# Subtraction and addition of the rotary units moved to GpSimd, with two sets of product tiles

### Which function is being tuned?

```python
q_lat = hidden_states @ Wq_down.T + bq_down        # 2048 -> 512
kv_lat = hidden_states @ Wkv_down.T + bkv_down
q_half = q_lat @ Wq_up.T + bq_up                   # 512 -> 1024
q = concatenate([q_half, rotary(q_half, cos, sin)], -1)
k_half = kv_lat @ Wk_up.T + bk_up
k = concatenate([k_half, rotary(k_half, cos, sin)], -1)
v = kv_lat @ Wv_up.T + bv_up
# rotary: x1, x2 = halves of x;  [x1*cos - x2*sin, x1*sin + x2*cos]
scores = q @ k.T / sqrt(128);  x = x + softmax(scores) @ v @ Wo.T + bo
x = x + moe(rmsnorm(layernorm(x)))                 # 8 experts, top 2, one shared expert
```

### What does the change do?

GpSimd does the subtraction and the addition of each unit once its four products are there; VectorE goes on to the next unit. `rsc` becomes two sets of four tiles, used in turn, and VectorE waits for the rotation two units back instead of the last one. GpSimd begins five bf16 copies ahead of the units, eight between them (one after every third), and five behind them; before it began all 18 in one row.

```diff
--- before.py
+++ after.py
@@ -209,7 +209,8 @@
         self.cos = [sb(f"cos{c}", S, F32, 131328 + c * 8192) for c in range(2)]
         self.sin = [sb(f"sin{c}", S, F32, 147712 + c * 8192) for c in range(2)]
         self.ang = sb("ang", 1024, F32, TAIL)
-        self.rsc = [sb(f"rsc{i}", 512, F32, TAIL + i * 2048 if i < 2 else 65664 + (i - 2) * 2048) for i in range(4)]
+        rsc_at = (TAIL, TAIL + 2048, 65664, 67712), (208192, 210240, 212288, 214336)
+        self.rsc = [[sb(f"rsc{i}_{k}", 512, F32, rsc_at[i][k]) for k in range(4)] for i in range(2)]
         self.kv_latT = [sb(f"kv_latT{m}", S, BF16, 168448 + m * 4096) for m in range(4)]
         self.W5 = sb("W5", 4 * H, BF16, 184832)
         self.rtmp = sb("rtmp", 1024, F32, 201216)
@@ -392,8 +393,22 @@
             kind, a, x = unit_at(W_BF[i])
             e.dma_start(out=d["w_bf"][i], in_=d["wgu"][a, x] if kind == "gu" else d["wdn"][a, x]).then_inc(self.pre_sem[i % 3], 16)
 
+        def rotated(u):
+            b, j = divmod(u, 4)
+            out, col = (self.q_h, b * 512) if b < 2 else (self.K_h, (b - 2) * 512)
+            rsc = self.rsc[u % 2]
+            e.wait_ge(self.rope_rd, u + 1)
+            e.tensor_sub(out[8 + j][:, col:col + 512], rsc[0][:, :], rsc[2][:, :]).then_inc(self.rope_done, 1)
+            e.tensor_add(out[12 + j][:, col:col + 512], rsc[1][:, :], rsc[3][:, :]).then_inc(self.rope_done, 1)
+
         e.wait_ge(self.xln_ready, 14)
-        for i in range(18):
+        for i in range(5):
+            to_bf16(i)
+        for u in range(24):
+            rotated(u)
+            if u % 3 == 2:
+                to_bf16(5 + u // 3)
+        for i in range(13, 18):
             to_bf16(i)
         e.wait_ge(self.va_out, 16)
         e.wait_ge(self.vd_out, 48)
@@ -799,7 +814,7 @@
 
         for u in range(24):
             b, j = divmod(u, 4)
-            out, bias, col = (self.q_h, self.bqup, b * 512) if b < 2 else (self.K_h, self.bkup, (b - 2) * 512)
+            bias, col = (self.bqup, b * 512) if b < 2 else (self.bkup, (b - 2) * 512)
             w = slice(col, col + 512)
             c_t, s_t = self.cos[j % 2][:, w], self.sin[j % 2][:, w]
             xa, xb = (self.bank(u % 2 * 2 + k) for k in range(2))
@@ -809,16 +824,14 @@
             if j == 0 and b >= 1:
                 block_max(b - 1)
             e.wait_ge(self.sq_ready, 2 * u + 1)
-            if u >= 1:
-                e.wait_ge(self.rope_done, 2 * u)
-            e.scalar_tensor_tensor(self.rsc[0][:, :], xa, ba, c_t, ALU.add, ALU.mult)
-            e.scalar_tensor_tensor(self.rsc[1][:, :], xa, ba, s_t, ALU.add, ALU.mult)
+            if u >= 2:
+                e.wait_ge(self.rope_done, 2 * (u - 1))
+            rsc = self.rsc[u % 2]
+            e.scalar_tensor_tensor(rsc[0][:, :], xa, ba, c_t, ALU.add, ALU.mult)
+            e.scalar_tensor_tensor(rsc[1][:, :], xa, ba, s_t, ALU.add, ALU.mult)
             e.wait_ge(self.sq_ready, 2 * u + 2)
-            e.scalar_tensor_tensor(self.rsc[2][:, :], xb, bb, s_t, ALU.add, ALU.mult)
-            e.scalar_tensor_tensor(self.rsc[3][:, :], xb, bb, c_t, ALU.add, ALU.mult).then_inc(self.rope_rd, 1)
-            e.wait_ge(self.rope_rd, u + 1)
-            e.tensor_sub(out[8 + j][:, w], self.rsc[0][:, :], self.rsc[2][:, :]).then_inc(self.rope_done, 1)
-            e.tensor_add(out[12 + j][:, w], self.rsc[1][:, :], self.rsc[3][:, :]).then_inc(self.rope_done, 1)
+            e.scalar_tensor_tensor(rsc[2][:, :], xb, bb, s_t, ALU.add, ALU.mult)
+            e.scalar_tensor_tensor(rsc[3][:, :], xb, bb, c_t, ALU.add, ALU.mult).then_inc(self.rope_rd, 1)
         block_max(5)
         e.wait_ge(self.rope_done, 48)
         for i in range(2):
```

### What does the profiler show before the change?

The page is one execution under the profiler, slowest core; times in us unless marked ns, Lnnn a source line. Parts: engine busy times, 40 slices in busy tenths (PEclk is TensorE's granted clock), DMA queues, the critical chain, the costliest instruction groups (busy, mean ns, idle before and its releaser), DMA issues.

```text
span 1609.8 us, 30131 instructions; the slowest of 8 cores (1589.4 to 1609.8 us)
## 1 busy us (share of the span) xinstructions
PE 1395.3 (87%) x9725; PEld 811.5 (50%) x9725; DVE 515.5 (32%) x1051; ACT 602.0 (37%) x848; POOL 232.8 (14%) x346
## 2 busy tenths in 40 slices
PE   1888876998899988999799899999999999977782
PEld 1444222455556655444334597777777764433331
DVE  5673599711111111455220132111111110131224
ACT  4554765087889985223200142111111112211120
POOL 2000000000000000000040100000000004464563
PEclk9999899999999999999899999999999999999896
DMA  9978999489999999545869899899999999999987
GB/s 231 221 168 98 115 108 111 59 92 116 109 106 184 163 128 110 165 157 153 166 153 208 172 165 202 168 185 197 183 196 187 238 303 306 287 292 301 273 259 234
DMA packets 61114, 292.40 MB, mean 182 GB/s; under 512 B 12080, under 2 KB 16176, under 8 KB 41520
## 3 DMA queue, kind: packets, MB, share of 16 engines
q0 software_dynamic: 39088, 182.39, 69.0%
q1 hardware_dynamic: 18576, 96.48, 18.7%
q10 hardware_dynamic: 3312, 11.61, 2.0%
HBM read 376.82 MB, written 97.55 MB: 295 GB/s over the span
## 4 chain that ended last, share of the span: by engine, by line
PE 66%; DMA 14%; issue 7%; DVE 6%; ACT 3%; POOL 2%; DVEq 0%; another core or an unknown queue 0%; ACTq 0%; SPq 0%; POOLq 0%
PE PS L1287 22%; PE PS L1121 8%; PE PS L1237 7%; PE PS L1141 7%; PE PS L1171 7%; DMA eo<-eo_st,eid 4%; PE PS L1034 4%; PE PS L1083 4%; DMA ring<-w_bf 3%; DMA g<-eo 2%; DMA out<-bt 2%; DMA ring<-wgu 2%; DMA x_in<-x_full 1%; ACT A_T L674 1%; PE PS L1298 1%
## 5 line engine op out<-in xcount | busy, mean ns | idle before, releaser
L1287 PE MATMUL PS<-ring,hTs 128*128 x2944 | 368.1, 271 | 7.2 <-DMA ring<-wgu 2.1
L1287 PEld LDWEIGHTS PS<-ring,hTs 128*128 128x128 bf16 x2944 | 281.7, 96 | 84.0 <-issue 22.3
L674 ACT ACTIVATE A_T<-PS,ebias 128x1024 bf16<-128x1024 f32 x256 | 263.9, 1113 | 79.7 <-PE PS L1121 78.6
L1141 PE MATMUL PS<-V,A_T 128*128 128x129 bf16 x2048 | 165.6, 224 | 20.5 <-issue 20.1
L1141 PEld LDWEIGHTS PS<-V,A_T 128*128 128x128 bf16 x2048 | 139.3, 100 | 85.4 <-issue 35.3
L1287 PE MATMUL PS<-ring,a_sp 128*128 x644 | 157.2, 385 | 17.7 <-DMA ring<-w_bf 16.8
L731 ACT ACTIVATE sg<-PS 128x128 f32<-128x128 f32 x184 | 51.1, 278 | 314.7 <-PE PS L1287 314.6
L1121 PE MATMUL PS<-q,K 128*128 128x512 bf16 x512 | 157.0, 388 | 10.2 <-issue 5.3
L991 DVE TENSOR_TENSOR at<-sg,PS 128x128 bf16<-128x128 f32 x184 | 53.0, 288 | 320.6 <-ACT sg L731 319.0
L745 ACT ACTIVATE eo_st<-PS 128x512 f32<-128x512 f32 x92 | 54.7, 597 | 203.9 <-DMA eo<-eo_st,eid 144.2
L1237 PE MATMUL PS<-hT,ring 128*128 128x512 bf16 x512 | 117.6, 392 | 4.5 <-issue 3.7
(11 more groups left out here) (197 smaller groups left out, 1293.8 us busy)
## 6 DMA issues: line engine op xcount, KB each, us to landing
ring<-wgu POOLq DMA_DIRECT2D x52, 1024.0 KB, 19.2
ring<-w_bf SPq DMA_DIRECT2D x44, 1024.0 KB, 20.0
w_bf<-wdn POOLq DMA_DIRECT2D x32, 1024.0 KB, 28.5
x_in<-x_full SPq DMA_DIRECT2D x16, 1024.0 KB, 10.6
g<-eo POOLq DMA_DIRECT2D x64, 256.0 KB
w_bf<-wgu POOLq DMA_DIRECT2D x12, 1024.0 KB, 28.1
x_t<-x_full SPq DMA_DIRECT2D x8, 1024.0 KB, 6.0
WoT<-woT POOLq DMA_DIRECT2D x1, 8192.0 KB, 62.4
```

The lines of the kernel that those rows point to most:

```text
L674: e.activation(self.A_T[:, third], self.PS[:, half], AF.Exp, bias=self.ebias[:, 0:1], scale=SCL).then_inc(self.exp_out, 1)
L1141: ins = e.matmul(self.PS[:, o0:o0 + 129], self.A_T[:, a0:a0 + P], V[:, v0:v0 + 129], start=False, stop=(kc == 15 and qc % 2 == 1))
L1287: ins = e.matmul(out, stat, self.ring_bytes[:, bass.ds(at + first, 2 * width)].bitcast(BF16), **flags)
```

### How fast was the old version?

| | |
|---|---|
| measured, median of three | 1603.41 us |
| profiled execution, its own time | 1611.45 us |
| span in the profile (slowest core) | 1609.8 us |
| busy: TensorE / VectorE / ScalarE / GpSimd | 1395.3 / 515.5 / 602.0 / 232.8 us |
| TensorE clock granted, slowest core | 0.958 |
| window 210 to 270 us (60 us, key units): TensorE / VectorE / ScalarE busy | 35.7 / 57.3 / 34.6 us |
| window 285 to 315 us (30 us, values): TensorE / VectorE busy | 29.6 / 23.4 us |

### What did the forecast say?

VectorE was taken to pace the 16 key units, then a loop through two PSUM pairs at 3.3 us a unit. A gain of 16 us, less under 1 us given back, went with a forecast of 1588 us, range 1581 to 1600.

### Faster or slower?

The kernel now needs 1.1% less time.

The kernel took 1588.26 us, median of six runs, against 1603.74 us before, also of six: ratio 0.989, 95% interval 0.986 to 0.992, which is 12.8 to 22.5 us off 1603.74. The profiled execution took 1587.12 us. Every ratio and range here leaves out runs in which one die was disturbed (one of these six, at 1686.12 us, without which the median is 1587.12 us); of the kernel with two sets in the experiments two runs of four remain, too few for an interval.

A forecast was written before the change was run, and what follows sets the result against it.

The forecast's parts named there:

- Main cause: In the 16 key units VectorE sets the pace; taking its subtraction and addition off removes about 1.4 us a unit.
- The first eight units bring nothing: In the first eight rotated units, 5.17 us apart, TensorE runs without a gap, so a lighter VectorE brings nothing.
- What binds next: In the key units, the loop through two PSUM pairs binds after the change: 6.55 us for two units, 3.3 us each.
- the first hand-over: In the loop through two PSUM pairs, last multiply to the matmuls of the unit after next: 0.4 us.
- The sum: Over the key units, 16 x (4.31 - 3.3) = 16 us gained, with under 1 us given back.
- GpSimd hides: In the key units, GpSimd's subtraction and addition take at most 3.0 us for the pair, hidden in 3.3 us.
- the bound of 1.5 us: For one GpSimd addition: 0.5 us per stream of 512, at most 1.5 us with two reads and a write.
- The strongest way to the other side: GpSimd additions of 2.5 us pace key units at some 5.2 us: 14 us more, 1617 us; slower overall given 0.09.
- The end of the units: After the units, VectorE waits for GpSimd before its constant columns, which gives back under 1 us.
- keeps its length: The value stage behind the units keeps its length and only moves forward.

### Why was the prediction right?

**Main cause.** The prediction said that VectorE paced the 16 key units and that taking its subtraction and addition, about 1.4 us a unit, off it would bring 16 us. That is what happened: VectorE, busy for 61.8 of the 64.6 us of the key units before, was busy for 42.5 of 48.1 us after; the units went from 4.31 to 3.21 us apart, 16.5 us over 15 intervals, and the kernel from 1603.74 to 1588.26 us. With the second set of product tiles but the arithmetic left on VectorE, a unit took 4.17 us, the stage from the first query product to the first matmul of the scores 153.4 us against 154.5 us before, and the kernel 1606.4 and 1606.7 us in its two runs; with the copies of expert weights alone moved the stage took 154.5 us and the kernel 1603.65 us. Neither explains the 137.4 us that the stage takes after the change.

**The first eight units bring nothing.** The prediction said so because TensorE has no gap there. Right: they start 5.17 us apart in both traces, with TensorE busy for 35.6 of 36.2 us in both.

**What binds next.** The prediction put the next limit at a loop: last product, matmuls of the unit after next, first square, four products; 6.55 us for two units. The trace after shows 6.40 us in the turn read here: 0.25 us from the product's end to the matmuls, 1.89 us of them, 0.10 us to ScalarE, 1.26 us until its first square is out, 0.17 us to VectorE, 2.73 us of products. The one term off by more than 0.03 us was the first hand-over, 0.25 and not 0.4 us. The prediction read it from one unit of the trace before (0.40 us); of the 14 key units whose matmuls waited there, 12 began them 0.25 or 0.26 us after the product's end. With a third pair of PSUM banks the units came down to 2.85 us though GpSimd's operations took as long as before, so it was this loop; the kernel took 1583.8 us, which the runs do not part from the change.

**The sum.** Its closeness is in part luck. The prediction counted 16 x (4.31 - 3.3) = 16 us for the units and gave back under 1 us. With the 15 intervals that the units have it would have been 15.2 us; 16.5 us came, as the loop was shorter than forecast; 0.8 us went back; and 1.4 us came from the value stage, where the prediction had nothing.

**GpSimd hides.** Right, inside the bound of 1.5 us that the prediction gave an addition: 1.27 us, the second begun 1.23 us after the first. The Trainium skill, GPSIMD Engine Reference, section Elementwise, has 4497 ns for 2048 elements; its quarter, 1.12 us, is an estimate below the 1.27 us of the trace. GpSimd's work hides because of the second set: with one set of product tiles the same operations made a key unit 5.46 us and the kernel 1629.3 us. The strongest way to the other side, an addition of 2.5 us that lets GpSimd pace the units, did not come.

**No contention.** The last of VectorE's four products took 742 ns on the median beside GpSimd's additions, and 741 ns before:

```profile
L818 DVE SCALAR_TENSOR_TENSOR rsc<-PS,bkup_sb,cos x16: 729/741/744, 215.5 to 280.1; 128x512 f32<-128x512 f32 x16
```

Nor did GpSimd lose by it: its subtraction took 1.27 us on the median here and with one set, where the two engines took turns. The Trainium skill, SBUF — State Buffer, section Who interferes with whom, says that a VectorE instruction with at most one SBUF input, outside the 2-port modes, does not contend with GpSimd. The products read one tensor from PSUM, one from SBUF and the bias, one number a partition, from SBUF too; taken so that the bias does not count as an input, the rule covers them, and the trace agrees.

**The end of the units.** The prediction had VectorE wait for GpSimd's last pair before it writes the constant columns of the value tiles, and give back under 1 us. It gave back 0.8 us: from the end of the last product to those columns it was 2.39 us before (280.86 to 283.25), 1.30 of them for the subtraction and the addition, and 3.23 us after (263.80 to 267.03), with 2.64 us of waiting.

**The value stage "keeps its length".** Wrong by a small term: from the first chunk VectorE took out to the first score it went from 42.4 to 41.0 us on the slowest core. TensorE's granted clock at its start goes with that (the last section): on three cores after the change the clock fell there, and they took 42.7, 42.7 and 43.5 us. With -16.5, +0.8 and -1.4 us the stretch is 17.1 us shorter, inside the 12.8 to 22.5 us of the measured gain; what else differs between runs is not resolved.

### What carries over to other kernels?

Work moved to a slower engine pays when the new engine stays inside the next limit's period and has its own buffers: 2.5 us of subtraction and addition a unit on GpSimd were free under a 3.2 us loop with two sets of tiles, and with one set they made this stage 22.7 us longer than before. Before moving work, add up the loop that will bind next, hand-overs included, each read from more than one unit; here it said how much of the 1.4 us a unit would arrive (1.0 us forecast, 1.1 measured). Freeing the buffer that closes that loop is then the next step: a third PSUM pair brought the units from 3.21 to 2.85 us, though the runs do not show it in the kernel's time.

### What was not expected?

TensorE's granted clock at the start of the value stage rose with the change on five of the eight cores. Before, on core 3, it was at 0.71 and 0.74 there (columns as in the windows above; the third line is the first half of the first):

```profile
278.00:286.00 8.00, 4.59 (x13) 1.59 (x12) 6.92 (x16) 1.40 (x2) 0.49 (x1) 0.71 0.74 83
286.00:290.00 4.00, 4.00 (x15) 1.60 (x14) 2.25 (x4) 0.28 (x2) 0.00 (x0) 0.74 0.90 98
...
278.00:282.00 4.00, 3.96 (x11) 1.31 (x9) 3.79 (x7) 0.00 (x0) 0.49 (x1) 0.59 0.60 68
```

After, on core 1, the same part of the work ran at 1.00:

```profile
266.00:270.00 4.00, 0.85 (x4) 0.42 (x5) 2.52 (x8) 1.54 (x3) 1.87 (x4) 1.00 1.22 133
270.00:276.00 6.00, 6.00 (x29) 2.74 (x28) 4.90 (x8) 0.15 (x1) 0.00 (x0) 1.00 0.81 87
```

A clock of 0.7 is a mix of the two levels, 2.4 GHz for part of the stretch and 1.2 GHz for the rest; 0.50 is the lower level throughout. The length of the value stage, from the first chunk taken out to the first score, goes with the clock in its first 6 us on every core of every trace:

| clock in the first 6 us | value stage, us | cores |
|---|---|---|
| 1.00 | 41.0 | five after the change (0, 1, 2, 3, 5) |
| 0.72 | 42.3 to 42.7 | all eight before, with the copies alone and with the third pair; two after the change (4, 6) |
| 0.50 to 0.54 | 43.3 to 43.8 | all eight with two sets on VectorE and with one set; one after the change (7) |

So the clock is worth some 1.3 to 2.8 us here, and the 1.4 us that the slowest core gained is no sure part of the change: one execution of each kernel was traced, and three of its cores did not have it. TensorE's matmuls came closer together in the key units ahead of the stage (3.2 instead of 4.3 us apart for the same work), but with the third pair they were closer still, 2.85 us, and the clock fell on all eight cores. Nor does the idle time just before explain it: core 1 idled 3.87 us there after the change, longer than the 3.41 us of core 3 before, whose clock had fallen already ahead of it (0.59 from 278 to 282 us, with TensorE busy for 3.96 of 4.00 us). Why the clock fell on some cores and not on others was not tried.
